# Two attentions run as one stream of units, with the rest of each chunk placed between later units

## The diff under test

The four passes over the quads are gone. Both attentions are one list of 32 jobs (layer, chunk, quad), 320 units in all, chunk by chunk: all four quads of a chunk come one after another, and layer b's jobs follow layer a's with no stage between. The maxima of a unit are made 8 to 20 units ahead, over the border between the layers too; only 8 are made alone, at the very start.

What follows from a chunk's attention (turning back, output projection, norms, feed-forward, layer b's keys and values) is cut into slots, one slot after each unit at most, which start when the chunk's last quad is done: for each chunk 12 `up` products, then eight halves of `down`, and so on. PE, ACT, DVE and POOL each take them at fixed places between the work of later units. Only the first two chunks' projections stand before the stream, and only the last chunk's output projection and feed-forward behind it.

Some parts change with it: scores have three banks instead of four and the exponential takes them in three pieces for a unit (one of 1024 columns and two of 512) instead of two of 1024; the values come two units behind the scores instead of one; the maxima's ring has three banks in the first half and two in the second (before: three for attention a, two for attention b), one bank (`BACK`) is for the slots; all maxima, also those off the diagonal, use the two-operand form that adds a mask and writes a bfloat16 copy (before: a plain reduce off the diagonal). The normalised tokens of the norms in the stream come from POOL and its `pow`, where DVE and ACT's square root made them. All heads' rows of keys and queries of a chunk stay in SBUF, so they are loaded once, not once for each quad, and the copies of values into `v_quad` are gone. In layer b the denominators are turned and inverted first and multiplied in before turning back to head order, so the output comes out with heads on partitions and needs no second turn.

```diff
-UNITS = [(c, kt) for c in range(CHUNKS) for kt in range(TPC * (c + 1))]
-NU = len(UNITS)
-FIRST = [UNITS.index((c, 0)) for c in range(CHUNKS)] + [NU]
...
-LEAD = 20
...
-SLOT = [n % 3 for n in range(NU - 1)] + [1]
+JOBS = [(layer, c, q) for layer in range(2) for c in range(CHUNKS) for q in range(QUADS)]
+UNITS = [(j, kt) for j, (_, c, _) in enumerate(JOBS) for kt in range(TPC * (c + 1))]
+MAXIMA = [(j, kc, i) for j, (_, c, _) in enumerate(JOBS) for kc in range(c + 1) for i in range(TPC)]
...
+FIRST = [UNITS.index((j, 0)) for j in range(len(JOBS))] + [NU]
...
+RAMP = 8
+LAG = 2
+TURN_LAG, DEN_LAG, OUT_LAG = 2, 1, {0: 1, 1: 3}
+SLOTS = 4
+AHEAD = [(0, 8), (4, 8), (12, 12), (36, 12), (44, 16), (84, 16), (92, 20), (140, 20), (164, 8), (172, 12),
+         (196, 12), (204, 16), (244, 16), (252, 20), (NU, 20)]
...
+def maxima_done(t):
+    return max(0, min(NU, t + 1 + ahead(t)))
...
+NEW_MAXIMA = {t: list(range(maxima_done(t - 1), maxima_done(t))) for t in STEPS}
...
+SCORE, RING, DEN, PV, BACK = 0, 3, 5, 6, 7
...
+def groups(n):
+    return [(0, 1), (1, 3), (3, 4)] if n % 3 == 2 else [(0, 2), (2, 3), (3, 4)]
...
+        size = 3 if t < HALF - 4 else 2
...
+    def feed_forward(t, f):
+        gap = 0 if t == TAIL else 1
+        i = NORMS.index(("f", f))
+        t = put(t, "norm", i) + 4 * gap
+        t = put(t, "turn", i) + gap
+        t = put(t, "gate", f) + gap
+        for m in range(HCH):
+            t = put(t, "up", f, m) + gap
+        for part in range(2 * TPC):
+            t = put(t, "down", f, part) + gap
+        return t
+    for c in range(CHUNKS):
+        t = max(t, FIRST[QUADS * (c + 1)] + LAG + OUT_LAG[0])
+        t = put(t, "back", c) + 1
+        t = put(t, "project", c) + 2
+        t = feed_forward(t, c) + 1
+        i = NORMS.index(("b", c))
+        t = put(t, "norm", i) + 4
+        t = put(t, "turn", i) + 2
+        t = put(t, "k", CHUNKS + c) + 2
+        for part in range(TPC):
+            t = put(t, "v", CHUNKS + c, part) + 1
...
+        end = FIRST[QUADS * (CHUNKS + c + 1)] + LAG + OUT_LAG[1]
+        t = max(t, end) if c < CHUNKS - 1 else TAIL
+        gap = 0 if t == TAIL else 1
+        t = put(t, "gelu", c) + 2 * gap
+        for part in range(TPC):
+            t = put(t, "project", CHUNKS + c, part) + gap
+        t = feed_forward(t + gap, CHUNKS + c)
...
+            pe.wait_ge(const["ones"], 2)
+            for t in STEPS:
+                n = t if 0 <= t < NU else None
+                new = NEW_MAXIMA[t]
+                if n is not None:
+                    pe_score(pe, n, 0)
+                if new:
+                    pe_maximum(pe, new[0], 1)
+                    pe_maximum(pe, new[0], 0)
+                if n is not None:
+                    pe_score(pe, n, 1)
+                    pe_score(pe, n, 2)
+                if new:
+                    pe_maximum(pe, new[0], 3)
+                    pe_maximum(pe, new[0], 2)
+                if n is not None:
+                    pe_score(pe, n, 3)
+                if 0 <= t - LAG < NU:
+                    pe_values(pe, t - LAG)
+                for m in new[1:]:
+                    for h in (1, 0, 3, 2):
+                        pe_maximum(pe, m, h)
+                for j in range(len(JOBS)):
+                    if MAX_STEP[j] + TURN_LAG == t:
+                        pe_turn_max(pe, j)
+                for j, (layer, _, _) in enumerate(JOBS):
+                    if layer == 1 and FIRST[j + 1] - 1 + LAG + DEN_LAG == t:
+                        pe_denominators(pe, j)
+                for j, (layer, _, _) in enumerate(JOBS):
+                    if FIRST[j + 1] - 1 + LAG + OUT_LAG[layer] == t:
+                        pe_out(pe, j)
+                for e in AT[t]:
+                    pe_behind(pe, e)
...
+            nc.scalar.activation(probs[:, n % SLOTS, first:end, 0:w], psum[:, b:b + end - first, 0:w], ACT.Exp,
+                                 scale=HD ** -0.5 if JOBS[j][0] == 0 else 1.0).then_inc(a["exp"], 1)
...
-                nc.vector.tensor_reduce(max_parts[:, h, i, kc:kc + 1], ring_bank(kind, stretch, e)[:, 0:w],
-                                            AX.X, ALU.max).then_inc(s["ring_free"], 1)
+            mask = above[:, 0:1].to_broadcast([P, CHUNK]) if kc < c else above[:, CHUNK - w:CHUNK]
+            dve.wait_ge(a["ring_full"], e + 1)
+            if e >= 2:
+                dve.wait_ge(a["ring_free"], e - 1)
+            nc.vector.tensor_tensor_reduce(above_out[:, e % 2, 0:w], bank[ENTRY_BANK[e]][:, 0:w], mask, 1.0, -3e38, ALU.add, ALU.max,
+                                           max_parts[:, j % 2, h, i, kc:kc + 1]).then_inc(a["ring_free"], 1)
```

More of the change, by code:

```diff
@@ L58 @@
-LEAD = 20
-SPLIT_LAG, TURN_LAG, OUT_LAG = 0, 2, 2
-SLOT = [n % 3 for n in range(NU - 1)] + [1]
[L66 to L111, removed]
@@ new lines, in maxima_done @@
+def maxima_done(t):
+    return max(0, min(NU, t + 1 + ahead(t)))
+LAST_STEP = NU + LAG + max(OUT_LAG.values())
+STEPS = range(-RAMP, LAST_STEP + 1)
+NEW_MAXIMA = {t: list(range(maxima_done(t - 1), maxima_done(t))) for t in STEPS}
+MAX_STEP = [next(t for t in STEPS if maxima_done(t) >= FIRST[j + 1]) for j in range(len(JOBS))]
+assert all(MAX_STEP[j] + TURN_LAG < FIRST[j] for j in range(len(JOBS)))
+SUMMED = [n for n, (j, kt) in enumerate(UNITS) if JOBS[j][0] == 1 and (kt == 0 or kt % 2 == 1)
+          and kt < TPC * JOBS[j][1] - 1]
@@ L139, in adds, with added_by, diagonals, width @@
 def adds(n):
     return sum(1 for m in SUMMED if m < n and UNITS[m][1] > 0)
+def added_by(n):
+    return adds(n + 1) if UNITS[n][1] > 0 else adds(n + 2)
+def diagonals(n):
+    return sum(1 for j, kt in UNITS[:n] if kt >= TPC * JOBS[j][1])
+def width(n):
+    j, kt = UNITS[n]
+    o = max(0, kt - TPC * JOBS[j][1]) * P
+    return CHUNK - o, o
+SCORE, RING, DEN, PV, BACK = 0, 3, 5, 6, 7
+def groups(n):
+    return [(0, 1), (1, 3), (3, 4)] if n % 3 == 2 else [(0, 2), (2, 3), (3, 4)]
+def group_of(n, h):
+    return next(g for g, (a, b) in enumerate(groups(n)) if a <= h < b)
@@ new lines, with projection, slots_behind, put @@
+ENTRY, ENTRY_BANK, ENTRY_BEFORE = ring_entries()
+MAX_ENTRIES_END = [max(ENTRY["max", m, h] for m in range(FIRST[j], FIRST[j + 1]) for h in range(QUAD)) + 1
+                   for j in range(len(JOBS))]
+NORMS = [("a", c) for c in range(CHUNKS)]
+for _c in range(CHUNKS):
+    NORMS += [("f", _c), ("b", _c)]
+NORMS += [("f", CHUNKS + c) for c in range(CHUNKS)]
+HEAD, TAIL = -RAMP - 10, LAST_STEP + 10
+def projection(kind, c):
+    return c if kind == "a" else CHUNKS + c
+def slots_behind():
+    out = []
+    def put(step, what, i, part=0):
+        out.append((step, what, i, part))
+        return step
+    for c in range(2):
+        put(HEAD, "norm", c)
+    for c in range(2):
+        put(HEAD, "turn", c)
+        put(HEAD, "q", c)
+        put(HEAD, "k", c)
+        put(HEAD, "v", c)
+    put(-RAMP, "norm", 2)
+    put(-RAMP + 2, "norm", 3)
+    t = -RAMP + 4
+    for c in (2, 3):
+        t = put(t, "turn", c) + 1
+        t = put(t, "q", c) + 2
+        t = put(t, "k", c) + 2
+        t = put(t, "v", c) + 1
+    def feed_forward(t, f):
[20 more added lines that the diff above has]
+            t = put(t, "v", CHUNKS + c, part) + 1
+    for c in range(CHUNKS):
+        end = FIRST[QUADS * (CHUNKS + c + 1)] + LAG + OUT_LAG[1]
[5 more added lines that the diff above has]
+        t = feed_forward(t + gap, CHUNKS + c)
+        assert t <= LAST_STEP - 3 or c == CHUNKS - 1
+    assert all(a[0] <= b[0] for a, b in zip(out, out[1:]))
+    return out
@@ new lines, with slot_banks @@
+BEHIND = slots_behind()
+AT = {t: [e for e, x in enumerate(BEHIND) if x[0] == t] for t in [HEAD, *STEPS, TAIL]}
+POOL_NORMS = [i for i in range(len(NORMS)) if any(x[1:3] == ("norm", i) and x[0] not in (HEAD, TAIL) for x in BEHIND)]
+HEAD_NORMS = [i for i in range(len(NORMS)) if i not in POOL_NORMS]
+def slot_banks():
+    banks, before, had, turn = [], [], {}, 0
+    for step, what, i, part in BEHIND:
+        if what in ("norm", "gelu"):
+            banks.append(None)
+            before.append(None)
+            continue
+        if what in ("down", "project") and part > 0:
+            banks.append(banks[-1])
+            before.append(None)
+            continue
+        b = BACK
+        if step == HEAD:
+            b = BACK - turn % 8
+            turn += 1
+        elif step == TAIL:
+            b = (BACK, 0, 1, 2, 3, 4)[turn % 6]
+            turn += 1
+        banks.append(b)
+        before.append(had.get(b))
+        had[b] = len(banks) - 1
+    return banks, before
@@ new lines, with freed @@
+SLOT_BANK, SLOT_BEFORE = slot_banks()
+def freed(e):
+    _, what, i, part = BEHIND[e]
+    if what == "turn" and NORMS[i][0] != "b":
+        return "yT", i + 1
+    if what == "turn":
+        return "rest", 2 * projection(*NORMS[i]) + 1
+    if what in ("q", "k"):
+        return "rest", 2 * i + "qk".index(what) + 1
+    if what == "v":
+        return "v_stored", values_count(i, part)
```

(160 more changed lines are left out.)

1310 lines of the change are left out of this document (587 added, 723 removed).

## What the kernel has to compute

```python
    x = L0_attn_a_x
    x = x + _L0_attn_a_ref(_layernorm(x, axis=-1), L0_attn_a_w_qkv, L0_attn_a_w_out)
    x = x + _L0_ffn_ref(_layernorm(x, axis=-1), ...)
    x = x + _L0_attn_b_ref(_layernorm(x, axis=-1), ...)
    x = x + _L0_ffn_ref(_layernorm(x, axis=-1), ...)
```

## Baseline

| what | value |
|---|---|
| time, median of 3 runs | 1354.24 us (1354.23 to 1357.86) |
| the profiled execution's own time | 1360.84 us |
| its span in the profile | 1359.1 us |
| PE busy | 1205.7 us (89%) |
| DVE busy | 882.2 us (65%) |
| ACT busy | 646.0 us (48%) |
| POOL busy | 332.9 us (24%) |
| chain that ended last | PE 62%, DVE 24%, issue 6%, ACT 5%, POOL 2% |

### Profiler output for the unedited kernel

The page is one execution under the profiler, slowest core; times in us unless marked ns, Lnnn a source line. Parts: engine busy times, 40 slices in busy tenths (PEclk is TensorE's granted clock), DMA queues, the critical chain, the costliest instruction groups (busy, mean ns, idle before and its releaser), DMA issues.

```text
span 1359.1 us, 20939 instructions
## 1 busy us (share of the span) xinstructions
PE 1205.7 (89%) x7712; PEld 420.3 (31%) x7712; DVE 882.2 (65%) x2298; ACT 646.0 (48%) x816; POOL 332.9 (24%) x466
## 2 busy tenths in 40 slices
PE   4899999999999888998788998998889888889898
PEld 2222222222222235673112222222222222227566
DVE  6888888888798415327867675667676767602431
ACT  2136756765676771213035553455445544675121
POOL 4010120121112101004113461245224522471100
PEclk9658988987898988999569997799999999999999
DMA  4800120120020000006300011001200020000000
GB/s 145 264 13 19 42 68 13 44 65 19 19 69 11 2 3 22 0 1 220 102 7 13 25 46 44 9 24 32 59 13 25 21 59 2 1 2 1 9 8 16
DMA packets 68597, 52.94 MB, mean 39 GB/s; under 512 B 7824, under 2 KB 67856, under 8 KB 68496
## 3 DMA queue, kind: packets, MB, share of 16 engines
q1 hardware_dynamic: 68496, 51.61, 12.7%
HBM read 29.17 MB, written 13.63 MB: 31 GB/s over the span
## 4 chain that ended last, share of the span: by engine, by line
PE 62%; DVE 24%; issue 6%; ACT 5%; POOL 2%; DMA 0%; DVEq 0%; ACTq 0%; POOLq 0%
DVE max_parts L956 17%; PE psum L620 16%; PE psum L583 15%; PE psum L751 6%; PE psum L634 6%; PE psum L739 6%; PE psum L604 4%; ACT probs_mem L834 3%; DVE above_out L961 2%; PE psum L648 2%; POOL y L456 2%; PE psum L708 1%; PE psum L561 1%; DVE vo_mem L1005 1%; DVE max_parts L961 1%
## 5 line engine op out<-in xcount | busy, mean ns | idle before, releaser
L834 ACT ACTIVATE probs_mem<-psum 128x1024 f32<-128x1024 f32 (+3 forms) x640 | 540.2, 895 | 366.9 <-PE psum L604 358.8
L956 DVE TENSOR_REDUCE max_parts<-psum 128x1 f32<-128x512 f32 x768 | 482.5, 683 | 84.5 <-PE psum L583 79.0
L583 PE MATMUL psum<-arena 48*128 48x512 bf16 (+3 forms) x1280 | 446.9, 396 | 80.9 <-DVE max_parts L956 49.1
L620 PE MATMUL psum<-probs_mem,v_quad 128*32 128x512 f32 (+3 forms) x2560 | 326.0, 583 | 9.5 <-POOL probs_mem L445 5.0
L604 PE MATMUL psum<-arena 51*128 51x512 bf16 (+3 forms) x1280 | 289.4, 371 | 12.0 <-ACT probs_mem L834 10.8
L961 DVE CUSTOM_DVE_ANT_0 above_out<-psum,above 128x384 bf16<-128x384 f32 (+3 forms) x512 | 230.1, 488 | 105.1 <-PE psum L583 100.6
L583 PEld LDWEIGHTS psum<-arena 48*128 48x128 bf16 x1280 | 108.8, 96 | 588.7 <-DVE max_parts L956 341.1
L443 POOL TENSOR_TENSOR carry<-carry 1x1 f32<-1x1 f32 x128 | 23.4, 183 | 415.5 <-ACT probs_mem L834 414.9
L456 POOL TENSOR_TENSOR y<-y,probs_mem 128x2048 f32<-128x2048 f32 x24 | 108.9, 4538 | 38.7 <-ACT probs_mem L834 38.2
L634 PE MATMUL psum<-probs_mem,ones 128*32 128x512 f32 (+3 forms) x896 | 103.6, 535 | 0.0
L604 PEld LDWEIGHTS psum<-arena 51*128 51x128 bf16 x1280 | 72.1, 97 | 71.3 <-ACT probs_mem L834 52.2
(11 more groups left out here) (86 smaller groups left out, 626.4 us busy)
## 6 DMA issues: line engine op xcount, KB each, us to landing
v_quad<-vo_mem SPq DMA_DIRECT2D x32, 256.0 KB, 3.0
arena<-rows_a_q SPq DMA_DIRECT2D x64, 96.0 KB, 2.4
arena<-rows_a_k SPq DMA_DIRECT2D x64, 96.0 KB, 2.6
arena<-rows_b_q SPq DMA_DIRECT2D x64, 96.0 KB, 2.3
arena<-rows_b_k SPq DMA_DIRECT2D x64, 96.0 KB, 2.5
w_sb<-in_w SPq DMA_DIRECT2D x2, 768.0 KB, 8.0
rows_a_q<-probs_mem SPq DMA_DIRECT2D x4, 384.0 KB, 2.8
rows_a_k<-probs_mem SPq DMA_DIRECT2D x4, 384.0 KB, 3.5
```

Source lines behind the costliest of these rows:

```text
L583: nc.tensor.matmul(to[:, 0:w], q_max[rows, c, h // 2, i * P:(i + 1) * P], k_max[rows, kc, h // 2, 0:w], start=True, stop=True).then_inc(s[ ...
L620: last = nc.tensor.matmul(bank[PV][32 * h:32 * h + 32, o:CHUNK], v_quad[:, kt, VW * h:VW * (h + 1)], probs[:, SLOT[n], h, 0:w], start=kt = ...
L834: nc.scalar.activation(probs[:, SLOT[n], heads, 0:w], psum[:, SCORE + 2 * pair:SCORE + 2 * pair + 2, 0:w], ACT.Exp, scale=scale).then_inc( ...
L956: nc.vector.tensor_reduce(max_parts[:, h, i, kc:kc + 1], ring_bank(kind, stretch, e)[:, 0:w], AX.X, ALU.max).then_inc(s["ring_free"], 1)
```

## Forecast, written ahead of the run

Layer a was taken as near full on DVE (480 us) and PE (445), layer b as PE bound. Start 55, layer a 520, layer b 635 and last chunk 40 made 1250 us, between 1185 and 1325 in 8 cases of 10.

## Timing with the edit

Slower: a run takes 10.9% more time than it did.

The changed kernel takes 1505.79 us (median of 4 runs, 1503.31 to 1514.65), the kernel before, run beside it, 1356.05 us (1354.23 to 1360.36). The ratio is 1.1095, with a 95% interval from 1.1062 to 1.1129: about 150 us slower. The profiled execution took 1503.9 us, its span is 1502.1 us.

The account below looks back on a forecast made before the run.

Parts of the forecast that it names:

- Both near full and in order: 520: Layer a: DVE 480 us in all and PE 445 us, both near full and in order, so 520 us.
- the last chunk's 40: End of the kernel: the last chunk's projection and feed-forward, alone behind the stream, take 40 us.
- The slots' own price: PE's time for slots between units: 110 us in layer a and 130 us in layer b.
- The 3.0 us for a unit of layer b: Layer b: PE bound, 160 units at about 3.0 us, from 180 us busy over some 60 units.
- The forecast of a gain: Whole kernel: idle and slow-clock time in openings, attention ends and between stages can go; 1250 us against 1354 before.
- DVE's dearer maximum: Both layers: masked maximum 0.73 us against 0.63 plain; the 768 off the diagonal add about 78 us of DVE.
- The named way to slower: Layer a DVE bound, PE gaps in every unit, clock at 0.6: some 150 us more, near 1400 us; slower: 0.12.
- the openings' level: Granted clock of 0.61 and 0.52 in the two openings, where PE worked at DVE's pace.
- One opening of the two: Kernel before: two openings of 75 and 60 us at low clock, of which one short ramp stays.
- the start: Start of the kernel: start and ramp together take 55 us.

## Review

### Why the prediction was wrong

**The main cause.** The kernel became 150 us slower because PE works through its program in order, and the changed program puts all that is always ready behind what waits. In each unit (four scores, four maxima of a later unit, the products with the values of an earlier one) it makes all maxima and scores first, then the values, then the slot. With a ring of two or three banks the last maxima wait for DVE, and with three score banks the fourth score waits for an exponential of the same unit. In a layer b unit with a slot, 5.03 us long, these waits end 2.1 us after its start, and 0.9 us of values, 1 us of ones and 1.1 us of slot stand behind them. With nothing but the values moved ahead of the third and fourth maximum and the fourth score, the kernel took 1362.87 us: 143 of the 150 us were gone. A layer b unit fell from 5.03 to 4.20 us, PE's waits for DVE and ACT before maxima and scores from 188 to 75 us, and its whole idle time in the two attentions from 199 to 111 us (86 in the kernel before). The Trainium skill says, in "PSUM — Partial Sum Buffer", section "Engine vs sequencer instructions", that TensorE may load weights early but that matmuls start and complete in program order; the trace agrees: in the unit of 5.03 us the values start 0.3 us after the last score that waited, not before it.

**What the change added, and what was there before.** The reordered kernel is not the old order put back, so its 143 us are not the price of one new wait. The kernel before had four score banks and, in attention a, the fourth maximum behind the values; there a slot-free unit went from 2.33 to 2.91 us at full clock. In attention b, in units without ones, it made all four maxima ahead of the values too, and these started 2.08 us in, as late as now; such a unit took 3.08 us and still does, and one with ones 3.80, now 3.98. New in layer b are the slots behind that wait, which add their whole 1.1 us (the feed-forward used to run in a stage without waits), and the fourth score's wait where no maxima are made (1.91 to 2.83 us in layer a). How the 150 us divide among these was not isolated.

**Either wait alone is enough.** Taking away only the wait for ACT (values ahead of the fourth score) gave 1502.82 us. Moving only the fourth maximum behind the values gave 1574.67 us, and a bare wait of 0.93 us for the exponential came out. A fourth score bank in layer a at the price of one ring bank gave 1532.12 us, though units without maxima fell from 2.83 to 1.53 us there. Two waits that end close together hide each other; the profile names the later one (134.0 us for DVE, 54.0 for ACT), and this was read at first as two theories of which one would be right.

**"Both near full and in order: 520", the step that failed.** The prediction priced layer a as the larger of DVE's and PE's sums, 480 us, plus 8%, and layer b as 160 units at 3.0 us of PE plus the slots, 610 us, plus 25 us for waits. A sum of busy time says what a unit costs if every engine always has something to do, which is a question of PE's order, and the order in the diff was not priced. Layer a's stretch took 600 us and the rest 828, against 520 and 675 forecast (635 with the last chunk's 40). PE sat idle for 83 us of layer a's stretch and 116 us of layer b's units. The slots' own price was right: by the starts of PE's products, idle time left out, they take 113 and 131 us, against 110 and 130 forecast. What was priced wrong is the rest, the units: 487 us in layer a (600 - 113), and 646 in layer b (777 - 131), or 4.0 us for each of its 160 against 3.0.

**The unit price was also too low by itself.** The 3.0 us for a unit of layer b were busy time over a rounded number of units: in those 200 us 56 units start, so 3.2 us busy and 3.6 us of elapsed time each, and over the whole attention 3.35 us (536 us for 160). With the waits covered, a layer b unit with ones and an `up` slot takes 4.20 us with no wait in it, so this is PE's own pace, and the stretch to the end took 743 us, not 675. The forecast of a gain rested on stages' idle time, but PE was as full in the stages (53 of 55 us) as in the stream, and total busy time of PE is 1200.6 us in the reordered kernel against 1205.7 before. Interleaving gave PE nothing to do that it did not already have, and the reordered kernel ends level with the kernel before, ratio 0.9998 (0.9953 to 1.0043). That it ends level is in part chance: its slots ride in the waits, but each takes longer than in a stage (1.06 us for an `up` product, 0.86 before).

**DVE's dearer maximum did not come.** The prediction added 78 us, 0.63 us for a plain maximum against 0.73 for the masked form, from the busy time of the instruction plus that of the accumulator read. Back to back two of them start 0.62 us apart in the changed kernel (0.61 for the next pair, at 1349.08 and 1349.69 us):

```profile
1347.19 0.69 DVE L1005 CUSTOM_DVE_ANT_0 above_out<-psum,above 128x512 bf16<-128x512 f32 x1 [1.64 <-PE psum L671]
1347.81 0.08 DVE L1005 DVE_READ_ACCUMULATOR2_ANT max_parts<- 128x1 f32 x1
1347.81 0.69 DVE L1005 CUSTOM_DVE_ANT_0 above_out<-psum,above 128x512 bf16<-128x512 f32 x1
```

The next instruction overlaps the end of the first and the accumulator read with it. The plain reduce takes 7.25 us for 12 in the kernel before, 0.60 each. PE's waits for the ring are alike too, 0.36 + 0.23 us in that layer b unit against 0.35 + 0.21 before. DVE's total went down, from 882.2 to 845.9 us, but norms and copies left it as well, so the total alone would not show it.

**The named way to slower was the wrong one.** It was layer a bound by DVE, with the clock at the openings' level. The time did end on that side, but DVE was busy for 402 of the 600 us of layer a's stretch, where 480 had been summed, and a slot-free unit there is 25% longer at full clock (2.91 against 2.33 us). The mean granted clock is 0.895 against 0.905, time at half clock 318 us against 261. Even if all work at half clock took twice its time, the 57 us more would make 28 of the 150 us; and the reordered kernel's profiled execution, 134 us shorter, spent 282 us at half clock, which by the same estimate makes at most 18 of the 134. The clock adds to the loss; it does not make it.

**What was right.** One opening of the two went, the first products with values come at 74 instead of 90 us (the start was forecast at 55), and the last chunk's projection and feed-forward behind the stream are all that is left of the stages. These gains are there (layer a's stretch is 54 us shorter than before once the order is mended, 552 against 606 us) but layer b's is 79 us longer (743 against 664 us), with layer a's last projection and feed-forward and that chunk's keys and values in it.

### What to carry to other kernels

Before interleaving work on an in-order engine, write down for one period of the loop which instruction waits for what of the same period, and put the work that is always ready, here values and slots, directly in front of those, not behind them. Price such a change by that period, not by busy sums; and where taking one wait away changes nothing, take both away before dropping the theory, because waits that end together hide each other. Look also whether the stages that are to be hidden leave the busy engine idle at all: where it is full in both, overlapping them can't pay.

### What the runs showed of the hardware

- A 512-wide masked maximum with its accumulator read runs every 0.61 to 0.62 us, nearly as fast as the plain reduce (0.60), though its two instructions are listed with 0.69 and 0.08 us.
- A single 512-wide score or maximum placed between other kinds of products costs 0.32 us (518.94 to 519.26 us with the values ahead of the fourth score), where a pair, one on the upper and one on the lower half of the rows, advances by 0.22 us for the two (1234.86 to 1235.08 us in the reordered kernel).
- A 512-wide `up` product takes 1.06 us of PE alone in a slot (1350.73 to 1351.79 us in the changed kernel) and 0.86 in a run of twelve (10.30 us in the kernel before, from 541.09 us).
- The kernel with the values ahead of both waits follows the clock: its ten executions go from 1348.53 us at a mean granted clock of 0.916 to 1374.47 us at 0.889.
